# A four-step transformer sequence on one core: when the second layer's scores and maxima are computed

### What does this kernel compute?

```python
# each layer, 16 heads of 9 channels
h = modulate(layernorm(x), shift_msa, scale_msa)
q, k, v = split(h @ W_qkv + b_qkv)            # third layer: q and k are normalised too
attn = softmax(q @ k.T * 9**-0.5)
x = x + gate_msa * (attn @ v @ W_proj + b_proj)
h = modulate(layernorm(x), shift_mlp, scale_mlp)
x = x + gate_mlp * (gelu(h @ W1 + b1) @ W2 + b2)         # first and third layer
x = x + gate_mlp * sum_e cw[:, e] * (gelu(h @ w1[e] + b1[e]) @ w2[e] + b2[e])   # second layer, e = 0..3
# at the end
U = qr(P).Q;  R = expm(skew(silu(cond) @ W.T + b))
x = x + ((x @ U) @ R - x @ U) @ U.T
```

### Which lines change?

In steps 5 to 8 (`mlp_end(u) > 3`) the eight pairs of scores of unit u+1 are spread over the groups as 2, 2, 1, 1, 1, 1, 0, 0 in place of 0, 2, 1, 2, 1, 1, 1, 0. Two pairs of one group stand at its places i = 0 and i = 2, one pair at i = 2. The second tree of maxima (of the odd heads' last four) moves from the start of group 7 to the start of group 6 in the same steps. The operations and their sizes stay the same.

```diff
@@ -77,12 +77,14 @@
     def scores_at(u, g, i):
 
 
-        counts = (0, 2, 1, 2, 1, 1, 1, 0) if mlp_end(u) > 3 else (0, 1, 2, 2, 1, 1, 1, 0)
+        counts = (2, 2, 1, 1, 1, 1, 0, 0) if mlp_end(u) > 3 else (0, 1, 2, 2, 1, 1, 1, 0)
         n, first = counts[g], sum(counts[:g])
         done = ((0, 0, 0, 0), (0, 0, 0, 1), (0, 1, 1, 2))[n]
         return range(2 * (first + done[i]), 2 * (first + done[i + 1]))
 
-    ODD_AT = {4: (0, 4), 7: (4, 8)}
+    def odd_at(u, g):
+        return {4: (0, 4), 6 if mlp_end(u) > 3 else 7: (4, 8)}.get(g)
+
     GATED_AT = 2, 6
     SPREAD_AT = 2
     VALUES_AT = {2: 0, 4: 1, 6: 2}
@@ -1538,8 +1540,8 @@
                         if u + 1 < NU:
                             for h in scores_at(u, g, i)[::2]:
                                 maxima(u + 1, h)
-                            if i == 0 and g in ODD_AT:
-                                odd_maxima(u + 1, *ODD_AT[g])
+                            if i == 0 and odd_at(u, g):
+                                odd_maxima(u + 1, *odd_at(u, g))
                         if g == 1 and i == 1 and 2 * B <= u + 2 < NU:
                             inverse_deviations(u + 2)
                         if i == 0 and u + 3 < NU and norm_at(u)[1] < H // 2 and g == NORMALISE_AT:
```

### What did one profiled run look like?

The page is one execution under the profiler, slowest core; times in us unless marked ns, Lnnn a source line. Parts: engine busy times, 40 slices in busy tenths (PEclk is TensorE's granted clock), DMA queues, the critical chain, the costliest instruction groups (busy, mean ns, idle before and its releaser), DMA issues.

```text
span 667.2 us, 11082 instructions
## 1 busy us (share of the span) xinstructions
PE 461.7 (69%) x3478; PEld 279.6 (42%) x3478; DVE 451.7 (68%) x1410; ACT 318.7 (48%) x454; POOL 272.8 (41%) x659
## 2 busy tenths in 40 slices
PE   2535966745736747567956987797699566886876
PEld 1302423413413424335744654475367433554544
DVE  7465687878878877766477665667675767647362
ACT  1312532623624525526837773593668275263521
POOL 6310156666656565555442552354235525101100
PEclk9755556756757857767977996698779779679999
DMA  7530621610200101102000020011002000100000
GB/s 197 154 89 1 195 81 44 205 50 7 74 15 28 55 0 55 28 0 81 2 2 0 4 78 2 0 40 44 1 0 69 14 1 29 54 1 1 2 10 27
DMA packets 47515, 29.04 MB, mean 44 GB/s; under 512 B 6036, under 2 KB 45534, under 8 KB 47332
## 3 DMA queue, kind: packets, MB, share of 16 engines
q1 hardware_dynamic: 46486, 27.90, 14.5%
q10 hardware_dynamic: 972, 0.44, 0.4%
HBM read 22.28 MB, written 5.94 MB: 42 GB/s over the span
## 4 chain that ended last, share of the span: by engine, by line
PE 38%; DVE 26%; issue 15%; POOL 11%; ACT 5%; DMA 2%; SPq 2%; ACTq 1%; POOLq 0%; DVEq 0%
PE A L1942 11%; PE D L1965 7%; DVE nm L1208 3%; PE O L1772 3%; PE D L1733 3%; DVE sc L1218 3%; PE A L1947 2%; DVE xh L1142 2%; DVE vb L1410 2%; DVE Pt L1273 2%; PE D L1977 2%; POOL qsc L799 2%; POOL qsc L804 2%; DVE cut L1093 2%; DVE nm L1220 2%
## 5 line engine op out<-in xcount | busy, mean ns | idle before, releaser
L1003 ACT ACTIVATE PT<-A 128x1024 f32<-128x1024 f32 x96 | 98.1, 1022 | 75.9 <-PE A L1758 75.5
L1942 PE MATMUL A<-h2T,W 128*128 128x256 f32 (+1 forms) x240 | 91.1, 474 | 0.4
L1733 PE MATMUL D<-KS,QS 54*128 54x256 bf16 x384 | 45.6, 320 | 62.4 <-DVE nm L1208 57.2
L929 ACT CAST sc<-D 128x512 bf16<-128x512 f32 x96 | 55.8, 584 | 69.2 <-PE D L1733 69.0
L797 POOL TENSOR_SCALAR qsc<-vb 64x1 f32<-64x1 f32 x64 | 19.3, 302 | 162.1 <-DVE vb L1410 162.1
L1208 DVE TENSOR_REDUCE nm<-D 128x2 bf16<-128x512 f32 x96 | 66.3, 691 | 24.6 <-PE D L1733 23.8
L1772 PE MATMUL O<-PT,V 128*32 128x256 f32 x768 | 66.1, 466 | 6.4 <-DVE ob L1239 5.9
L751 POOL TENSOR_TENSOR rstd<-ve,mhalf 128x2 f32<-128x2 f32 x24 | 16.9, 703 | 88.3 <-DVE ve L1134 88.3
L1942 PEld LDWEIGHTS A<-h2T,W 128*128 128x128 f32 (+1 forms) x240 | 42.5, 223 | 23.1 <-issue 18.2
L1733 PEld LDWEIGHTS D<-KS,QS 54*128 54x128 bf16 x384 | 14.9, 101 | 86.4 <-issue 54.8
L959 ACT ACTIVATE G<-A 128x1024 f32<-128x1024 f32 (+1 forms) x48 | 33.4, 701 | 30.6 <-PE A L1947 29.7
(11 more groups left out here) (277 smaller groups left out, 995.8 us busy)
## 6 DMA issues: line engine op xcount, KB each, us to landing
parts_scratch<-parts SPq DMA_DIRECT2D x36, 144.0 KB
QS<-parts_scratch SPq DMA_DIRECT2D x144, 36.0 KB
KS<-parts_scratch SPq DMA_DIRECT2D x132, 36.0 KB
W<-in_L_cond_w_dram SPq DMA_DIRECT2D x10, 288.0 KB
gates<-gates_scratch SPq DMA_DIRECT2D x3, 576.0 KB, 5.3
W<-in_L_cond_W_dram SPq DMA_DIRECT2D x1, 1134.0 KB
WF<-in_L_cond_w_dram SPq DMA_DIRECT2D x5, 216.0 KB
x<-in_x_dram SPq DMA_DIRECT2D x4, 144.0 KB, 3.6
```

Source lines behind the costliest of these rows:

```text
L929: release(nc.scalar.copy(sc[:, h // 2, :, :], D(name)[:, :].rearrange("p (n k) -> p n k", n=NT)), name)
L1003: release(nc.scalar.activation(PT[:, n % NPT, :, :], A(name)[:, :, :], ACT.Exp, scale=SCALE), name)
L1733: last = mm(d[e][:, k * T:(k + 1) * T], QS[i][rows, h // 2, k * P:(k + 1) * P], KS[i][rows, h // 2, :], start=True, stop=True)
L1942: mm(o, W1[L][:, e, c * P:c * P + rows], h2T[:, :], start=True, stop=False)
```

### What were the times without the change?

| what | before |
|---|---|
| median of 3 runs | 671.16 us (669.26 to 675.68) |
| profiled execution, its own time | 668.94 us |
| its span in the profile | 667.2 us |
| mean granted TensorE clock | 0.766 |
| TensorE (PE) busy | 461.7 us, 69% |
| VectorE (DVE) busy | 451.7 us, 68% |
| ScalarE (ACT) busy | 318.7 us, 48% |
| GpSimd (POOL) busy | 272.8 us, 41% |
| chain that ended last | PE 38%, DVE 26%, issue 15%, POOL 11%, ACT 5% |

### What was predicted before the run?

Taken as bounds: ScalarE and three PSUM buffers in the first two groups, then TensorE, then last scores to maxima. 3.3 + 0.6 - 1.8 = 2.1 us a step, 8.4 in four: 671.2 - 8.4 = 662.8 us, between 656.5 and 669.5.

### Did it help?

Slower: a run takes 3.4% more time than it did.

The kernel with the change takes 693.97 us (median of 4 runs, 693.04 to 695.08), the one before 670.21 us (667.90 to 675.68): a ratio of 1.0343, with a 95% interval of 1.0277 to 1.0409. It is slower by 3.4%.

A forecast was written before the change was run, and what follows sets the result against it.

The forecast's parts named there:

- What bounds the step: Steps 5 to 8: ScalarE and three PSUM buffers in the first two groups, then TensorE, then last scores to maxima.
- The end's gain, 3.3 us a step: Step end: TensorE's 4.2 us gap ahead of transposing the maxima closes and all behind moves up, gaining 3.3 us.
- The 12.9 us "in four step ends": TensorE's wait for the maxima, summed over four step ends: 12.9 us, so 3.2 us each, taken as 3.3.
- The order on VectorE: Step end: the tree goes ahead of the last mixture, so the maxima are ready when TensorE gets there.
- The pairs moved off the TensorE-bound groups, 0.6 us a step: Two score pairs of 0.32 us each leave the TensorE-bound groups, gaining 0.6 us a step.
- The start's loss, 1.8 us a step: First group: two added casts and the D buffers' handing round together lose 1.8 us a step.
- The 1.1 us for two casts: First group: ScalarE has two more casts before the second layer norm's transposes, 1.1 us a step.
- the ring: First group: handing D buffers round between VectorE and ScalarE delays the second exponential by perhaps 0.7 us.
- The strongest way to the other side: Step start: the D ring stalls TensorE 5 us a step; four steps lose 1 us each, 675 us; no own chance.
- The sum, -2.1 us a step: Each changed step: 3.3 + 0.6 - 1.8 = 2.1 us saved, 8.4 us in four.

### Why the kernel became slower, and where the prediction failed

Some words first. The change acts in the four pipeline steps in which the second layer's experts run, steps 5 to 8. A step is counted here from one attention output projection to the next. Its start reaches to the gate's product (the matmul for the experts' weights, right behind the second layer norm's transposes); its end begins where TensorE transposes the row maxima of the scores. The tree is VectorE's row maxima of the odd heads. The division is VectorE's scaling of the attention's values, ahead of the projection. A rotation step is a piece of the final rotation's QR factorisation: VectorE starts it, GpSimd works on it for about 4 us, and the next piece on VectorE waits for that. The copies of v are ScalarE's copies of new attention values to SBUF, inside the start.

The change makes the kernel 3.4% slower, 693.97 us against 670.21, and it has two main causes, one at either end of the steps 5 to 8. The new score counts alone give 1.0184 of the time before, the earlier tree alone (with one pair of scores moved from group 6 to group 4 to make room for it) 1.0158, both together 1.0343; the four steps take 9.4, 7.8 and 15.4 us more.

First cause: scores in the first group hold up the start. TensorE can start a pair of scores only when VectorE has taken the maximum of the pair before, because a pair needs two of three PSUM buffers. In step 5 a turn took 1.26 us (0.39 us of matmuls, 0.70 us of the maximum, the rest handover), or 1.46 us where the same matmuls took 0.61 us. The norm's transposes stand behind these pairs in TensorE's program. In step 5 the first pair's maximum waits for the norm on VectorE, so two more pairs cost two whole turns: the gate's product comes 12.22 us behind the projection in place of 8.84. Cutting VectorE's maxima there to a quarter of the columns brought the turns down to 0.86 us and the start to 11.05 us. Cutting ScalarE's casts in the same way left it at 12.24 us. In steps 6 to 8 the two turns reach the gate's product through VectorE: it waits for the maximum of the fourth pair (2.01 us in step 6 with the new counts alone, 2.42 us with the whole change). ScalarE's two added casts run beside that and end a little earlier; with the maxima cut, the casts end last in step 6, and about 1.0 us of its loss stays.

Second cause: the tree stands ahead of a rotation step on VectorE. Before, the 1.9 us tree ran while GpSimd worked. Put ahead of the step, it delays GpSimd's start. VectorE then waits 1.99 us for GpSimd, and in step 5 the division starts 3.75 us after its values are ready. With the tree moved behind the rotation step and no pair in the first group, the loss is gone: 676.09 us, 1.0033 (1.0000 to 1.0066) of before, where the tree ahead of the step made it 685.45 us. The Trainium skill, "PSUM — Partial Sum Buffer", section "Engine vs sequencer instructions", says that VectorE's queue is strictly first in, first out. The trace agrees: the division's transpose, whose values were ready at 344.71, starts at 348.46, behind the rotation step that waited till 346.45.

The prediction's steps, one by one:

- What bounds the step: the three PSUM buffers at the start, TensorE in the middle, the chain from the last scores to the maxima at the end. The first two were right: from the gate's product to the maxima, PE is busy 32.38 of 32.75 us in step 5 after the change. The third was half of the truth, as the next point shows.
- The end's gain, 3.3 us a step, from closing TensorE's gap ahead of the maxima. This is the step that failed, where it said that all behind the maxima "moves up". The gap was real (4.2 us in step 6) and did close: the maxima were transposed 11.6 us sooner in four steps. But the projection didn't follow. It waited for the division, and that stands on VectorE behind the rotation steps, which were already 5.2 us apart before (335.38 and 340.60). In the kernel before, the last values and VectorE's own way to the division ended within 0.4 us of each other in steps 5 to 7. Even with the tree well placed, the four stretches from the gate's product to the projection take 169.20 us against 169.51: a gain of 0.1 us a step. With the rotation steps also a group sooner they took 162.54 us, 6.7 less, so that chain was in the way; the 7.5 us that this cost at the starts ate it up.
- The size of the same term. The 12.9 us "in four step ends" took in a wait of 5.18 us at the end of step 4, which the change leaves as it is. The waits in steps 5 to 8 are 2.57, 2.57, 2.57 and 1.46 us, 9.2 in all. So even if everything had moved up, this term was 2.3 us a step and not 3.3.
- The order on VectorE. The prediction took only the tree's place against the mixture of the experts, and missed that it also crossed a rotation step. With the tree alone moved, this turned a gain of nothing into a loss of 1.5 us a step (5.9 us in four).
- The pairs moved off the TensorE-bound groups, 0.6 us a step. Right: the new counts alone make the way from the gate's product to the projection 2.0 us shorter in four steps, 0.5 each.
- The start's loss, 1.8 us a step. The place was right, the size wasn't: 2.8 us with the new counts alone and 3.3 us with the whole change. The 1.1 us for two casts is near what they do on ScalarE's side in step 6 (0.95 us), but they don't end last there, and in step 5 they have no part; what was priced too low is the ring, two turns of 1.26 to 1.46 us in place of 0.7 us. Of the 13.3 us in four starts, 2.2 us lie ahead of the copies of v, in matmuls that are the same in both kernels and ran at a lower granted clock (0.59 in place of 0.82 in step 6); the prediction had no term for that.
- The strongest way to the other side, a buffer ring that costs 5 us a step and 675 us in all, named one of the two causes, and not the other.
- The sum, -2.1 us a step, against +3.9 us measured (15.4 in four). The rest of the difference between the two profiles, 8.2 us behind the changed steps and 1.4 us ahead of them, is time in which identical work ran; behind them the granted clock was 0.77 in place of 0.87. All other variants' profiles show this stretch at 143.9 to 147.4 us as well, even where their changed steps were no longer than before. The unchanged kernel's 30 runs fall into 667.9 to 671.2 us and 674.4 to 678.3 us, and its profile is of the lower group. So it isn't shown that these 9.6 us are the change's own, and their cause stays open.

### What carries over to other kernels?

A wait that ends last on one engine (here TensorE's for the maxima) is worth its length only if nothing else ends at nearly the same time; look on each engine for what stands between the released work and the next milestone, and for its slack, before the gap is counted as gain. When an instruction is moved up on an engine that runs in order, check every round trip to another engine that it crosses: here 1.9 us of work inside a 4 us round trip cost nothing, and ahead of it 1.5 us a step. A ring of buffers that holds one item and a half makes each added item cost a whole turn, producer, consumer and handover (1.3 to 1.5 us here), and not the producer's 0.4 to 0.6. And when a sum of waits is read from a window, check that the window holds the steps that the change touches and no others: here one foreign wait was 5.2 of 12.9 us.

### What did the runs show of the hardware?

- The same four score matmuls took 0.39 us in some places and 0.61 in others, 1.3 us apart in step 5; in the start of step 5 the mean granted clock was 0.78 after the change, and 0.89 before it.
- 984 identical matmuls took 102.2 us of PE time in one profile and 114.4 in another, at granted clocks of 0.87 and 0.77, and the stretch was 8.2 us longer. The unchanged kernel's 30 runs lay in two groups, 667.9 to 671.2 us and 674.4 to 678.3 us, 1.6% from end to end, so a difference below 1% between two single profiles of this kernel says nothing by itself.
- GpSimd's two power operations of 64 by 1 element took 0.59 and 0.58 us on average over 64 of each, and make over a quarter of the rotation's round trip of 4 us (0.56 + 0.55 of 4.02 in step 5 before).
- The turn of the score ring follows the consumer: with VectorE's maximum cut from 0.70 to 0.30 us, it fell from 1.26 to 0.86 us.
